# Criss-cross attention on one core: the blocks of the next image in two parts during the passes

**Trace summary.** The page is one execution under the profiler, slowest core; times in us unless marked ns, Lnnn a source line. Parts: engine busy times, 40 slices in busy tenths (PEclk is TensorE's granted clock), DMA queues, the critical chain, the costliest instruction groups (busy, mean ns, idle before and its releaser), DMA issues.

```text
span 3948.7 us, 68593 instructions
## 1 busy us (share of the span) xinstructions
PE 3870.5 (98%) x27588; PEld 3558.3 (90%) x27588; DVE 2079.8 (53%) x3220; ACT 1117.9 (28%) x1827; POOL 599.0 (15%) x492
## 2 busy tenths in 40 slices
PE   8999999999999999999999999999999999998899
PEld 7888999989999899998999989998999989998799
DVE  2247444674446744466444764447544574446644
ACT  2245111451115411154111731126211351114300
POOL 0024000340004300061000700016000240004200
PEclk9999999999999999999999999999999999999899
DMA  6546699768997599965999659996699867997399
GB/s 180 168 118 190 207 307 302 230 203 245 306 298 232 180 266 297 311 227 166 271 316 300 228 156 295 315 286 207 182 308 306 256 192 223 308 302 227 110 299 272
DMA packets 1002374, 967.03 MB, mean 245 GB/s; under 512 B 55760, under 2 KB 820560, under 8 KB 1002064
## 3 DMA queue, kind: packets, MB, share of 16 engines
q1 hardware_dynamic: 913888, 875.09, 75.1%
q10 hardware_dynamic: 88176, 87.57, 7.1%
HBM read 632.92 MB, written 329.52 MB: 244 GB/s over the span
## 4 chain that ended last, share of the span: by engine, by line
PE 94%; DVE 3%; DMA 1%; ACT 1%; POOL 1%; issue 0%; SPq 0%; POOLq 0%; DVEq 0%; ACTq 0%
PE ps L385 40%; PE ps L467 34%; PE ps L393 10%; PE ps L421 3%; PE ps L432 3%; PE ps L475 2%; PE ps L457 1%; DVE e_col L731 1%; DVE e_row L728 1%; PE ps L447 1%; DVE e_col L739 1%; DMA ring_a<-values 1%; DMA x_in<-x_dram 0%; POOL e_row L836 0%; POOL e_col L836 0%; ACT ring_a L575 0%
## 5 line engine op out<-in xcount | busy, mean ns | idle before, releaser
L385 PE MATMUL ps<-w_hi,x_hi 128*128 128x512 f32 x1824 | 735.6, 403 | 15.7 <-DVE x_lo L667 15.5
L677 DVE COPY v_out<-ps 128x512 f32<-128x512 f32 x288 | 198.4, 689 | 998.1 <-PE ps L385 859.4
L385 PE MATMUL ps<-w_hi,x_lo 128*128 128x512 f32 x1824 | 718.0, 394 | 0.0
L385 PE MATMUL ps<-w_lo,x_hi 128*128 128x512 f32 x1824 | 715.4, 392 | 0.0
L543 ACT ACTIVATE v_out<-ps 128x512 f32<-128x512 f32 x288 | 171.2, 594 | 1596.6 <-PE ps L385 1128.2
L751 DVE SCALAR_TENSOR_TENSOR sums<-ps,gamma_bv,sums 128x384 f32<-128x384 f32 x768 | 460.8, 615 | 294.8 <-PE ps L467 292.0
L748 DVE TENSOR_TENSOR sums<-ps,sums 128x384 f32<-128x384 f32 x768 | 419.2, 556 | 282.1 <-PE ps L467 277.9
L467 PE MATMUL ps<-e_row,ring_a 96*128 96x96 f32 x4096 | 480.6, 278 | 3.4 <-DMA ring_a<-values 3.4
L467 PEld LDWEIGHTS ps<-e_row,ring_a 96*128 96x128 f32 x4096 | 474.2, 195 | 4.0 <-DMA ring_a<-values 4.0
L467 PE MATMUL ps<-e_col,ring_a 96*128 96x96 f32 x4096 | 475.1, 276 | 0.3 <-DVE sums L751 0.2
L467 PEld LDWEIGHTS ps<-e_col,ring_a 96*128 96x128 f32 x4096 | 469.7, 193 | 1.2 <-issue 0.3
(11 more groups left out here) (71 smaller groups left out, 5390.2 us busy)
## 6 DMA issues: line engine op xcount, KB each, us to landing
ring_a<-values SPq DMA_DIRECT2D x1024, 192.0 KB, 6.0
values<-v_out SPq DMA_DIRECT2D x576, 256.0 KB, 4.8
sums<-x_dram SPq DMA_DIRECT2D x384, 384.0 KB, 7.3
out_dram<-sums SPq DMA_DIRECT2D x384, 384.0 KB, 5.5
ring_b<-values SPq DMA_DIRECT2D x512, 192.0 KB, 6.2
x_in<-x_dram ACTq DMA_DIRECT2D x167, 512.0 KB, 7.0
x_in<-x_dram SPq DMA_DIRECT2D x61, 512.0 KB, 5.0
ring_a<-x_dram SPq DMA_DIRECT2D x60, 512.0 KB, 5.1
```

Source lines behind the costliest of these rows:

```text
L385: mm = nc.tensor.matmul(ps[:, V_BANK + t, 0:C], v[p][:, k, t * P:(t + 1) * P], w[:, k, :], start=(i == 0), stop=(i == V_STEPS - 1))
L677: nc.vector.tensor_copy(v_out[1][:, :], ps[:, V_BANK + 1, 0:C]).then_inc(v_kept[1], 1)
```

**Old kernel.**

| what | value |
|---|---|
| median of 3 runs | 3950.29 us (3945.93 to 3952.62) |
| the profiled execution: time, span | 3951.38 us, 3948.7 us |
| TensorE matmuls busy | 3870.5 us, 98% |
| VectorE busy | 2079.8 us, 53% |
| ScalarE busy | 1117.9 us, 28% |
| mean transfer rate | 245 GB/s |
| granted TensorE clock, mean of the span | 0.988 |

**Reference program.**

```python
# x: (8, 512, 96, 96); Wq, Wk: 64 x 512; Wv: 512 x 512
q = einsum('oc,bchw->bohw', Wq, x) + bq;  k, v likewise
e_h = einsum('bchw,bcgw->bhwg', q, k)      # along columns, diagonal set to -inf
e_w = einsum('bchw,bchv->bhwv', q, k)      # along rows
attn = softmax(concatenate([e_h, e_w], -1), -1);  a_h, a_w = attn[..., :H], attn[..., H:]
out = gamma * (einsum('bcgw,bhwg->bchw', v, a_h) + einsum('bchv,bhwv->bchw', v, a_w)) + x
```

**Change tried.** In the passes a block no longer runs as 36 matmuls ahead of one unit. Ahead of unit k (4, 12, 20, ...) stand its last 21 matmuls, and its first 15 (all of the first V tile, three of the second) stand ahead of the unit four places earlier (0, 8, 16, ...). Only TensorE's order is changed; the orders of the other engines and all semaphores stay.

```diff
     STEPS = 3 * V_STEPS
+    HALF_STEPS, HALF_GAP = V_STEPS + V_STEPS // 4, GAP // 2
...
-                    for i in blocks_before(k):
-                        beside(i)
+                    if not alone:
+                        for i in blocks_before(k):
+                            block_steps((b + 1) * NB + i, HALF_STEPS, STEPS)
+                        for i in blocks_before(k + HALF_GAP):
+                            block_steps((b + 1) * NB + i, 0, HALF_STEPS)
```

**Effect.** The kernel now needs 1.2% more time.

The changed kernel takes 3994.92 us (median; 3991.93 to 3995.55), against 3950.26 us for the kernel before in the same set of runs: ratio 1.0117, 95% interval 1.0103 to 1.0130, so 44.7 us slower. The profiled execution took 3991.93 us, with a span of 3989.4 us. TensorE's busy time rose from 3870.5 to 3898.2 us, still 98% of the span, with the same 27588 matmuls.

A forecast was written before the change was run, and what follows sets the result against it. The prediction took TensorE to bound the kernel in the passes. It summed 3950 + 48 (stalls) + 5 (changes between units and block) + 3 (late V copies) = 4006 us, range 3980 to 4035, with chance 0.86 for slower.

The forecast's parts named there:

- The mechanism: Passes, single x buffer: no matmul saved; room for the next block's split falls from 7.12 to 3.56 us, so TensorE stalls.
- The stall: TensorE at each block's first half, except a pass's first block: estimated 0.3 us, 7 x 23 = 161 times, 48 us.
- 0.17 us of lateness: Before a block's first half: weights wanted at 1517.25, x_lo ends at 1517.42, so TensorE stalls about 0.17 us plus release.
- The additional changes between units and blocks: TensorE in the passes: one more change from units to block and back per block, 168 x 0.03 = 5 us.
- The 3 us for late V copies on VectorE: VectorE's waits for a store before its V copy (22 times, 138.6 us) sometimes push x_lo later still: 3 us.
- The way named for ending not slower: First half of a block: x_lo ends just before four units do, wait stays hidden, only the changes remain: 3955 us.

**Why the prediction was right, and where it was too high.**

**The main cause is the wait of TensorE for the low part of x (x_lo).** Cutting a block in two and placing the first part four attention units behind the block before it, in place of eight, left 3.56 us for reusing the single x buffer, and VectorE finished `x_lo` just too late in every period. With the first half six units behind, the wait is gone, and with VectorE making `x_lo` one unit earlier it is gone but for seven places with 8.1 us; the kernel then takes only 0.17% (0.07 to 0.27) or 0.20% (0.10 to 0.30) more than before, instead of 1.17%. So about 1.0%, or 39 us, of the 44.7 us is that wait by the times of the kernels; by the periods of the trace it is 45 us, of which some was made up elsewhere (below). With the first half only three units behind, the kernel was 5.7% slower than before.

**The mechanism was predicted as it is**: no matmul saved; `x_lo` of the next block made behind the second unit on VectorE; the weights wanted 0.24 us ahead of the end of four units. In the changed kernel `x_lo` ended at 1543.35 us, the load started at 1543.41, and the half took 3.68 us in place of 3.46 with a gap of 0.04 (row units) to 0.10 us (column units) ahead of it. That column units are worse fits VectorE's time for one, 0.62 us against 0.56 for a row unit, which stands ahead of `x_lo`.

**The stall was forecast at 0.3 us in 161 blocks, 48 us.** It came to about 0.28: a pass grew by 7.17 us, of which the changes take 24 x 0.03 = 0.8 us, and 6.4 / 23 = 0.28; times 161 that is 45 us. That 0.3 lies so near is partly luck. The prediction worked it out from row units alone, as 0.17 us of lateness, the release, and something for a weight load no longer hidden. In the changed kernel the load began 0.25 us later than wanted among row units, and the period lost 0.26 us, so the weight load added next to nothing; column units, which it did not look at, lost 0.32 us.

**The additional changes between units and blocks were put at 5 us**, from 0.03 us for each, for which the prediction names no row. With the first half six units behind, so with the same number of changes and no wait, the kernel took 7.2 us more than before (3 to 10.6); the period went from 14.07 to 14.10 us, which is 168 x 0.03 = 5 us.

**The 3 us for late V copies on VectorE did not come.** VectorE's waits for a store of V fell from 138.6 to 13.3 us. Those of ScalarE rose from 468.4 us (46 times) to 959.5 us (130 times), because the first V tile is made earlier while the previous one's store is still issued at the same unit; TensorE did not have to wait for it, as none of its 161 gaps in the passes is longer than 0.10 us. The effect itself exists: with VectorE making `x_lo` one unit earlier, copies that had waited for a store did hold up `x_lo`, in the seven places with 8.1 us.

**The sum, 4006 us, was 11 us too high.** Some 6 us are the stall (45 us for 48) and the late V copies (0 for 3). The rest lies outside the passes' periods: seven passes grew by 50 us, but the profiled spans differ by 40.7 us, since the kernel before ran parts of its first pass and of four softmax stages at a lower granted clock (0.98 and 0.99), and the changed one less so. Whether the change has a part in that, or single executions just differ so, was not tested; the kernel before was 3945.9 to 3952.6 us long in its own four runs.

**The way named for ending not slower**, that the wait stays hidden behind matmuls still running, failed: where nothing holds it, the load starts 0.24 us before they end (1520.81 against 1521.05 in the kernel before), and an `x_lo` that ends 0.05 us before their end is late. The busy share of TensorE shows nothing of this, 98% before and after. The Trainium skill, "Perfetto Trace Analysis", section "Identifying the Most-Contended Engine", holds the busy share of matmuls for no good measure of how close a kernel is to its limit, and names the weight loads' busy share as one to use. This case's traces agree: the weight loads' share went from 90% to 89%.

**What to carry to other kernels.**

When a block is cut and its parts are moved apart, measure the room that the earlier order gave to the reuse of each single buffer, and set it against the chain that must run in it, in the order in which each engine gets to it. The chain here was 3.5 us after a room of 7.1 was cut to 3.6, and the weights are wanted ahead of the last matmul's end. Where the part can go two units later, or the refill one place earlier, try that first: each took the cost from 1.2% to 0.2%. Neither made the kernel faster than with whole blocks, since TensorE had no wait there for the cutting to remove.

**What the runs showed of the hardware that was not expected.**

Gaps of 1.0 us ahead of each block, in the kernel with the first half three units behind, were followed by a lower granted clock in some periods: 1.00 in one and 0.90 in the next after gaps alike, where 15 matmuls of 512 columns took 5.24 us (at 0.68) in place of 3.68. That happened in 19 of 161 places and cost 30 us beside the gaps themselves; what sets the 19 apart is not shown. With VectorE making `x_lo` one unit earlier such gaps are rare, and yet two of them, of 1.04 and 2.15 us, were followed by a half of 5.24 and 5.27 us at 0.68 and 0.67; another of 2.14 us was not. In the changed kernel, where TensorE lost about 0.3 us a period and its gaps were 0.04 to 0.10 us, only one half took over 4.2 us (4.83 us), right at the start of a pass.
